# A four-layer graph network: node statistics of two units per instruction, one multiplied scale, and one coefficient product on GpSimd

**Profiler page.** The page is one execution under the profiler, slowest core; times in us unless marked ns, Lnnn a source line. Parts: engine busy times, 40 slices in busy tenths (PEclk is TensorE's granted clock), DMA queues, the critical chain, the costliest instruction groups (busy, mean ns, idle before and its releaser), DMA issues.

```text
span 3892.5 us, 89706 instructions
## 1 busy us (share of the span) xinstructions
PE 3206.7 (82%) x24327; PEld 2715.2 (70%) x24328; DVE 3274.6 (84%) x12083; ACT 2620.0 (67%) x6627; POOL 1822.8 (47%) x1288
## 2 busy tenths in 40 slices
PE   3484788898888889888888988888898888888898
PEld 2273667677676777767677776767777676786777
DVE  4889988989898898988889898988989888897930
ACT  2484775849667585866759586675858668594843
POOL 1172653719255272834628272552727346282720
PEclk7596889999898999989999998989999899999999
DMA  3010102011020200202021020202002020110200
GB/s 85 30 49 30 52 4 75 21 43 64 15 77 6 74 28 31 71 12 75 16 64 33 31 66 14 77 12 68 29 31 71 9 77 17 47 39 9 65 1 22
DMA packets 142473, 159.52 MB, mean 41 GB/s; under 512 B 12720, under 2 KB 100400, under 8 KB 142128
## 3 DMA queue, kind: packets, MB, share of 16 engines
q1 hardware_dynamic: 142128, 155.57, 13.3%
HBM read 142.94 MB, written 12.58 MB: 40 GB/s over the span
## 4 chain that ended last, share of the span: by engine, by line
PE 24%; issue 23%; POOL 23%; ACT 13%; DVE 13%; DVEq 1%; POOLq 1%; ACTq 1%; DMA 0%; SPq 0%
POOL v_z L570 16%; PE n_bank_c L1619 7%; POOL v_prstd L577 5%; PE n_bank_d L1636 4%; PE n_bank_d L1637 4%; PE n_bank_d L1633 3%; ACT v_diag L777 2%; ACT v_rows L815 2%; PE n_bank_b L1694 2%; PE n_bank_c L1615 1%; PE n_bank_a L1504 1%; DVE v_normed L1182 1%; ACT v_pair L880 1%; ACT v_junk L679 1%; DVE v_tangent L1332 1%
## 5 line engine op out<-in xcount | busy, mean ns | idle before, releaser
L570 POOL TENSOR_TENSOR v_z<-v_z,all_bc_L_gnn_be 128x512 f32<-128x512 f32 x620 | 787.5, 1271 | 84.1 <-DVE v_z L1136 74.6
L777 ACT ACTIVATE v_diag<-all_ident,v_value 128x128 f32<-128x128 f32 x2480 | 754.0, 386 | 0.3
L1535 PE MATMUL n_bank_d<-v_diag,v_msg 128*128 128x128 f32 x4960 | 630.9, 281 | 46.0 <-ACT v_msg L772 23.3
L577 POOL TENSOR_TENSOR v_prstd<-v_pvar,all_neg_half 128x8 f32<-128x8 f32 x310 | 511.5, 1650 | 268.0 <-DVE v_pvar L1129 238.1
L1535 PEld LDWEIGHTS n_bank_d<-v_diag,v_msg 128*128 128x128 f32 x4960 | 587.1, 194 | 54.2 <-issue 27.9
L1619 PE MATMUL n_bank_c<-all_l_wsd,v_fT 128*128 128x256 f32 x1792 | 455.8, 397 | 0.0
L1526 PE MATMUL n_bank_b<-v_parts,v_onehot 128*128 128x128 f16 x4960 | 343.7, 227 | 124.7 <-ACT n_bank_b L726 124.6
L721 ACT ACTIVATE v_fT<-n_bank_d,all_l_c 128x256 f32<-128x256 f32 x256 | 119.7, 473 | 460.8 <-PE n_bank_d L1637 460.6
L1526 PEld LDWEIGHTS n_bank_b<-v_parts,v_onehot 128*128 128x128 f16 x4960 | 296.8, 101 | 173.9 <-ACT n_bank_b L726 162.5
L1526 PE MATMUL n_bank_c<-v_parts,v_onehot 128*128 128x128 f16 x4960 | 340.5, 225 | 83.8 <-ACT n_bank_c L726 83.6
L1619 PEld LDWEIGHTS n_bank_c<-all_l_wsd,v_fT 128*128 128x128 f32 x1792 | 359.1, 200 | 69.1 <-issue 0.5
(11 more groups left out here) (278 smaller groups left out, 6672.0 us busy)
## 6 DMA issues: line engine op xcount, KB each, us to landing
v_spread<-slot_rows SPq DMA_DIRECT2D x310, 256.0 KB, 3.2
v_adj_l<-in_adj SPq DMA_DIRECT2D x128, 256.0 KB, 4.2
v_adj_x<-in_adj SPq DMA_DIRECT2D x64, 256.0 KB, 3.8
v_ring<-in_x SPq DMA_DIRECT2D x16, 512.0 KB, 5.8
out_x<-v_xout SPq DMA_DIRECT2D x64, 128.0 KB, 1.9
slot_rows<-v_indexT SPq DMA_DIRECT2D x16, 256.0 KB, 2.0
w_wu<-in_L_gnn_wu SPq DMA_DIRECT2D x4, 192.0 KB, 2.5
all_W<-in_L_gnn_W SPq DMA_DIRECT2D x2, 128.0 KB, 4.3
```

The lines of the kernel that those rows point to most:

```text
L570: nc.gpsimd.tensor_tensor(z[par][:, units], z[par][:, units], wide(bc["L2_gnn_be1"])[:, units], ALU.add).then_inc(sem["z_ready"], 1)
L577: nc.gpsimd.tensor_tensor(prstd[:, par], pvar[:], minus_half, ALU.pow).then_inc(sem["prstd_ready"], 1)
L777: ins = nc.scalar.activation(diag[par][:, u], ident[:], ACT.Copy, scale=value[:, u, bass.ds(slot, 1)])
L1535: ins = nc.tensor.matmul(ps_agg[:, u // NB, (u % NB) * P:(u % NB + 1) * P], msg[par][:, u], diag[par][:, u], start=False, stop=False, skip ...
```

**Starting point.**

| before | |
|---|---|
| median of 3 runs | 3895.19 us (3886.22 to 3901.16) |
| profiled execution | 3894.31 us, span 3892.5 us |
| mean granted clock of TensorE | 0.908 of full speed |
| busy PE / DVE / ACT / POOL | 3206.7 / 3274.6 / 2620.0 / 1822.8 us |
| GpSimd lines in the chain of waits | L570 16%, L577 5% of the span |
| one slot stage, one mixed stage of a full group | 85.5 us, 146.5 us (1104 to 1189.5, 1189.5 to 1336) |
| DVE L987 and L1040, BATCH_NORM_STATS2, 128x128 to 128x6 | 640 times, 279 to 280 ns each |
| DVE L1144, BATCH_NORM_STATS2 over two units in PSUM | 1240 times, 421 ns each |
| DVE L990 and L1045, BATCH_NORM_AGGREGATE | 640 times, 153 to 154 ns each |
| DVE L1008 v_normed, L1015 v_hn | 128 times each, 591 (x104) or 428 ns (x24), and 531 ns |
| DVE L1302 and L1306, passes over the coefficients | 64 times each, 687 ns each |
| DVE L1288 and L1298, subtraction of the same shape | 64 times each, 1366 ns and 687 ns |

**Computes.**

```python
def _layernorm(x, axis=-1, eps=1e-5):
    m = jnp.mean(x, axis=axis, keepdims=True)
    v = jnp.var(x, axis=axis, keepdims=True)
    return (x - m) / jnp.sqrt(v + eps)

def _L0_gnn_ref(x, adj, W, b):
    in_degrees = jnp.sum(jnp.abs(adj), axis=-1)
    norm = jnp.power(in_degrees + EPS, -0.5)[..., None]
    support = jnp.matmul(x, W)
    out = jnp.einsum('bmn,bnh->bmh', adj, support * norm) * norm
    return jax.nn.elu(out + b)

# layer 1, for every pair of nodes
    sub = mobius_add(-p1, p2, c)
    sn = _norm(sub)
    lam = 2.0 / jnp.maximum(1.0 - c * _sqnorm(p1), MIN_NORM)
    x_local = 2.0 / sc / lam * _atanh(sc * sn) * sub / sn
    att = jax.nn.sigmoid(left[:, :, None] + right[:, None, :] + att_b) * adj
    support_t = jnp.einsum('bij,bijd->bid', att, x_local)

# layer 2, for every pair of nodes
    msg = gelu(_layernorm(m_j + m_i + b1, g1, be1))
    agg = jnp.einsum('bijo,bij->bio', msg, adjacency)
    updated = _layernorm(jnp.concatenate([node_features, agg], axis=-1) @ W2 + b2, g2, be2)

# the network
    h = jnp.maximum(_layernorm(x, axis=-1), 0.0)
    x = x + _L0_gnn_ref(h, adj, ...)
    h = jnp.maximum(_layernorm(x, axis=-1), 0.0)
    x = x + _L1_gnn_ref(h, adj, ...)
    h = jnp.maximum(_layernorm(x, axis=-1), 0.0)
    x = x + _L2_gnn_ref(h, adj, ...)
    h = jnp.maximum(_layernorm(x, axis=-1), 0.0)
    x = x + _L3_gnn_ref(h, adj, ...)
```

**Change tried.**

- A set of node statistics was eight BATCH_NORM_STATS2, a drain and eight BATCH_NORM_AGGREGATE. It is now four BATCH_NORM_STATS2, each over two units whose features are read alternately, so that the even and the odd statistics of the instruction are those of one unit each. Mean and sum of squared deviations are used as they come out, with the factor 1/128 put into the instruction that adds epsilon. The kernel has five sets in a mixed stage.
- Layer 0 multiplied by `rstd` in one step and by `norm` in the next. The two are multiplied first, into `both`; then come the normalisation with `both` and a maximum with 0 over two units per instruction. The normalisation moves from ahead of `scale_adjacency` to where the second step stood.
- The coefficients were two passes on VectorE, by `total` and by `gate`. GpSimd now multiplies `total` and `gate`, and VectorE makes one pass.

```diff
--- before.py
+++ after.py
...
@@ -623,9 +622,13 @@
                 if u:
                     pool.wait_ge(sem["mv3_ready"], g + 1)
                     pool.sem_inc(keep["held"], 1)
-                    nc.gpsimd.tensor_scalar(var3[:], mv3[:, :, 1], LN_EPS, 1.0, ALU.add, ALU.mult).then_inc(sem["var3_ready"], 1)
+                    nc.gpsimd.tensor_scalar(var3[:], mv3[:, :, 2], 1.0 / D, LN_EPS, ALU.mult, ALU.add).then_inc(sem["var3_ready"], 1)
                     pool.wait_ge(sem["var3_ready"], g + 1)
                     nc.gpsimd.tensor_tensor(rstd3[:], var3[:], minus_half, ALU.pow).then_inc(sem["rstd3_ready"], 1)
+                if l1:
+                    for b in range(GB):
+                        pool.wait_ge(sem["coef_ready"], done + (b + 1))
+                        nc.gpsimd.tensor_tensor(gate[:, b], total[:, b], gate[:, b], ALU.mult).then_inc(sem["weight_ready"], 1)
                 if l1:
                     pool.wait_ge(sem["norm2_ready"], a + 1)
                     nc.gpsimd.tensor_tensor(small["norm1"][:], small["norm2c"][:], half[:], ALU.pow).then_inc(sem["norm1_ready"], 1)
@@ -982,38 +985,37 @@
                         v.tensor_tensor(whole[:, two], whole[:, two], part[:, t, two], ALU.subtract)
                         dve.drain()
 
-            def layernorm_sums(xg, stat, mean_var):
-                for u in range(UNITS):
-                    v.bn_stats(stat[:, u], xg[:, u])
-                dve.drain()
-                for u in range(UNITS):
-                    ins = v.bn_aggr(mean_var[:, u], stat[:, u])
+            def layernorm_sums(xg, stat):
+                for q in range(UNITS // 2):
+                    ins = v.bn_stats(stat[:, 2 * q:2 * q + 2].rearrange("p u c -> p (u c)"),
+                                     xg[:, 2 * q:2 * q + 2].rearrange("p u d -> p d u"))
                 return ins
+
+            def spread_of(stat, var_):
+                return v.tensor_scalar(var_[:], stat[:, :, 2], 1.0 / D, LN_EPS, ALU.mult, ALU.add)
 
             def layer0_stats(z_):
                 dve.wait_ge(x_in, z_ * 16 + 16)
                 dve.sem_inc(keep["held"], 1)
-                layernorm_sums(nodes(z_), stats, mv0)
+                layernorm_sums(nodes(z_), mv0)
                 dve.drain()
-                v.tensor_scalar(var[:], mv0[:, :, 1], LN_EPS, None, ALU.add).then_inc(sem["var0_ready"], 1)
+                spread_of(mv0, var).then_inc(sem["var0_ready"], 1)
 
             def layer0_eps(z_):
                 dve.wait_ge(sem["degree_ready"], z_ + 1)
                 v.tensor_scalar(degree_eps[:], degree[:], L0_EPS, None, ALU.add).then_inc(sem["eps_ready"], 1)
 
-            def layer0_normed(z_):
+            def layer0_scaled(z_):
                 dve.wait_ge(sem["rstd0_ready"], z_ + 1)
+                dve.wait_ge(sem["norm_ready"], z_ + 1)
+                v.tensor_tensor(both[:], rstd[:], norm[:], ALU.mult)
+                dve.drain()
                 xg = nodes(z_)
                 for u in range(UNITS):
-                    v.tensor_scalar(normed[:, u], xg[:, u], mv0[:, u, 0:1], rstd[:, u:u + 1], ALU.subtract, ALU.mult)
+                    v.tensor_scalar(normed[:, u], xg[:, u], mv0[:, u, 1:2], both[:, u:u + 1], ALU.subtract, ALU.mult)
                 dve.drain()
-
-            def layer0_scaled(z_):
-                dve.wait_ge(sem["norm_ready"], z_ + 1)
                 for b in range(GB):
-                    for u in range(b * NB, (b + 1) * NB):
-                        ins = v.tensor_scalar(hn[:, u], normed[:, u], 0.0, norm[:, u:u + 1], ALU.max, ALU.mult)
-                    ins.then_inc(sem["hn_ready"], 1)
+                    v.tensor_scalar(hn[:, of(b)], normed[:, of(b)], 0.0, None, ALU.max).then_inc(sem["hn_ready"], 1)
 
             def layer0_z(z_):
                 for b in range(GB):
@@ -1036,15 +1038,11 @@
                         .then_inc(sem["x0_ready"], 1)
                 dve.wait_ge(sem["x0_ready"], z_ * GB + GB)
                 dve.sem_inc(keep["held"], 1)
-                for u in range(UNITS):
-                    v.bn_stats(stats[:, u], xg[:, u])
+                layernorm_sums(xg, mv)
                 dve.drain()
 
             def layer0_variance(z_):
-                for u in range(UNITS):
-                    v.bn_aggr(mv[:, u], stats[:, u])
-                dve.drain()
-                v.tensor_scalar(var[:], mv[:, :, 1], LN_EPS, None, ALU.add).then_inc(sem["var1_ready"], 1)
+                spread_of(mv, var).then_inc(sem["var1_ready"], 1)
 
             def needed_slots(a):
                 dve.wait_ge(sem["signed"], a * (2 * UNITS) + 2 * UNITS)
@@ -1093,15 +1091,15 @@
                 eight(full, False)
 
             def node_stats(a):
-                layernorm_sums(nodes(a), nstats, nmv)
+                layernorm_sums(nodes(a), nmv)
                 dve.drain()
-                v.tensor_scalar(nvar[:], nmv[:, :, 1], LN_EPS, None, ALU.add).then_inc(sem["nvar_ready"], 1)
+                spread_of(nmv, nvar).then_inc(sem["nvar_ready"], 1)
 
             def normalise_nodes(a):
                 xg = nodes(a)
                 dve.wait_ge(sem["nrstd_ready"], a + 1)
                 for u in range(UNITS):
-                    ins = v.tensor_scalar(normed[:, u], xg[:, u], nmv[:, u, 0:1], nrstd[:, u:u + 1], ALU.subtract, ALU.mult)
+                    ins = v.tensor_scalar(normed[:, u], xg[:, u], nmv[:, u, 1:2], nrstd[:, u:u + 1], ALU.subtract, ALU.mult)
                     if u % HALF == HALF - 1:
                         ins.then_inc(sem["normed_ready"], 1)
 
@@ -1228,14 +1226,14 @@
                     v.tensor_tensor(upd[:], flat_agg.rearrange("p (u d) -> p u d", u=UNITS), wide(bc["L2_gnn_b2"]),
                                     ALU.add).then_inc(sem["upd_read"], 1)
                     dve.drain()
-                    layernorm_sums(upd, nstats, nmv)
-                    dve.drain()
-                    v.tensor_scalar(nvar[:], nmv[:, :, 1], LN_EPS, None, ALU.add).then_inc(sem["upd_var_ready"], 1)
+                    layernorm_sums(upd, nmv)
+                    dve.drain()
+                    spread_of(nmv, nvar).then_inc(sem["upd_var_ready"], 1)
 
                 def update_normed():
                     dve.wait_ge(sem["upd_rstd_ready"], g + 1)
                     for i in range(UNITS):
-                        v.tensor_scalar(unormed[:, i], upd[:, i], nmv[:, i, 0:1], nrstd[:, i:i + 1], ALU.subtract, ALU.mult)
+                        v.tensor_scalar(unormed[:, i], upd[:, i], nmv[:, i, 1:2], nrstd[:, i:i + 1], ALU.subtract, ALU.mult)
                     dve.drain()
                     v.tensor_tensor(scaled[:], unormed[:], wide(bc["L2_gnn_g2"]), ALU.mult).then_inc(sem["upd_scaled"], 1)
 
@@ -1245,14 +1243,14 @@
                     v.tensor_tensor(xg, xg, scaled[:], ALU.add).then_inc(sem["x2_ready"], 1)
                     dve.wait_ge(sem["x2_ready"], g + 1)
                     dve.sem_inc(keep["held"], 1)
-                    layernorm_sums(xg, nstats, mv3).then_inc(sem["mv3_ready"], 1)
+                    layernorm_sums(xg, mv3).then_inc(sem["mv3_ready"], 1)
 
                 def last_normed(units):
                     xg = nodes(g)
                     flat = h3[:].rearrange("p b k d -> p (b k) d")
                     dve.wait_ge(sem["rstd3_ready"], g + 1)
                     for i in units:
-                        v.tensor_scalar(flat[:, i], xg[:, i], mv3[:, i, 0:1], rstd3[:, i:i + 1], ALU.subtract, ALU.mult)
+                        v.tensor_scalar(flat[:, i], xg[:, i], mv3[:, i, 1:2], rstd3[:, i:i + 1], ALU.subtract, ALU.mult)
 
                 def last_features():
                     dve.drain()
@@ -1298,12 +1296,9 @@
                         v.tensor_tensor(pair[:, b, 0], pair[:, b, 0], pair[:, b, 1], ALU.subtract)
                     dve.drain()
                     for b in range(GB):
-                        dve.wait_ge(sem["coef_ready"], a * GB + (b + 1))
-                        v.scalar_tensor_tensor(total[:, b], pair[:, b, 0], 0.5, total[:, b], ALU.mult, ALU.mult)
-                    dve.drain()
-                    for b in range(GB):
-                        dve.wait_ge(sem["gated"], a * GB + (b + 1))
-                        v.tensor_tensor(pair[:, b, 0], total[:, b], gate[:, b], ALU.mult).then_inc(sem["c_ready"], 1)
+                        dve.wait_ge(sem["weight_ready"], a * GB + (b + 1))
+                        v.scalar_tensor_tensor(pair[:, b, 0], pair[:, b, 0], 0.5, gate[:, b], ALU.mult, ALU.mult)\
+                            .then_inc(sem["c_ready"], 1)
 
                 def tangents():
                     for b in range(GB):
@@ -1399,8 +1394,6 @@
                     clamp_norms(1)
                 if u:
                     update_normed()
-                if l0:
-                    layer0_normed(z_)
                 if l3:
                     scale_adjacency(0)
                     scale_adjacency(1)
@@ -1462,7 +1455,7 @@
                 if l1:
```

(17 more changed lines are left out.)

**Estimate beforehand.** GpSimd leads the slot stage; VectorE, ScalarE and TensorE take turns in the mixed stage. Path terms sum to about 2.0 us, 2.2 with small gains, over 15 full groups 33 us: 3861 us, range 3835 to 3889.

**Effect.** Run time went down by 1.5%.

The changed kernel takes 3833.09 us (median of 4 runs, 3831.1 to 3834.59) against 3892.12 us before (4 runs, 3886.22 to 3901.16): ratio 0.9847, 95% interval 0.9828 to 0.9866, or 59 us less. It is faster, as forecast, but the gain is nearly twice the 34 us that the prediction gave it, and the time lies 2 us under the stated range.

The account below looks back on a forecast made before the run.

Parts of the forecast that it names:

- the last set: Statistics before the slots, awaited by TensorE's last transposes: 0.4 to 0.8 us, as a ScalarE table load ends there too.
- 0.2 us: Set inside VectorE's 15 us on the chain after 1293 us: only its statistics pass is on the path, 0.2 us.
- The first set: Statistics at the mixed stage's start, ahead of the norm ScalarE waits for: 1.0 us a group on the path.
- The slot stage: Stage alternating with the mixed stage: left alone by the change, GpSimd leading its chain of waits; no gain named there.
- The coefficient pass: One VectorE pass of 2.5 us removed ahead of a wait for ScalarE's exponential: gives nothing by itself.
- The rival: GpSimd's products slow VectorE's slot search: 3.1 us eats the gain, 5.1 us stall gives 3924 us; slower given chance 0.05.
- VectorE's saving: Work removed from VectorE by statistics, layer 0 scaling and coefficients: some 10 us of 123 per group, little on the path.

**Why the prediction was right in direction and too small.**

**The main cause.** The kernel gained 59 us (ratio 0.9847). The largest part comes from the end of the mixed stage, where TensorE waits for VectorE's normalised nodes before its last transposes. This wait was 1.7 us and is 0.3 us. It saves twice. VectorE reaches the node statistics' end 1.3 us sooner after the move of layer 1 (0.94 us of removed work, and 0.35 us of a pause of VectorE that has gone from there), and TensorE no longer falls to half clock behind the wait, which is worth another 1.3 us. Together that is 2.6 of 3.7 us a group. With the statistics ahead of the slots alone changed, one set of five, the kernel took 3846.2 us (ratio 0.9884), 46 of the 59 us. With TensorE merely kept busy through the wait by products of zeros, and nothing removed, the time from the transposes to the slots fell by 1.63 us a group and the kernel took 3882.31 us (0.9976).

**The step that failed: the last set was put at 0.4 to 0.8 us a group.** The prediction saw that TensorE waits there, and capped the gain by a table load of ScalarE that ends at the same time. (Its terms on the path, 1.0, 0.6 in the middle and 0.2 us, make 1.8 and not the 2.0 that it gives; that is small beside the miss.) The cap is there: in the group shown, relative to the start of its stage, ScalarE's first copy behind the load came 0.9 us earlier while the transposes came 1.7 us earlier. What it left out is how TensorE runs after a wait. The trace of the kernel before already held the evidence: the four transposes behind the wait of 1.71 us took 0.66 us and the next four 1.11 us, and the granted clock of that stretch was 0.66. The Trainium skill, "TensorE: Matmul & The Clock Gate", section "HAM oscillation — how this bites in real kernels", tells of matmul streams broken by waits that run at the lower clock afterwards. The traces agree, with 3.4 us at 1.2 GHz a group in all twelve groups read before, and none after; the waits in the section's example last 3 to 5 us, while here 1.7 us was enough. The term measured 2.6 us. It also left out VectorE's pause of 0.42 us ahead of the aggregations of that set, which the trace of the kernel before shows.

**A step in the time, not a slope.** The prediction added its terms. They don't add: the set ahead of the slots alone gave 46 us, all the rest without it 46 us (3846.46 us, ratio 0.9883), both together 59 us. Each half alone brings the wait under the length at which the clock fell in these runs, the second one by luck: nothing was removed at that place, but VectorE's pause ahead of the aggregations was gone, and the transposes came 0.35 us sooner after the move. As to the clock, it fell behind waits of 1.7 to 1.9 us (in all twelve groups of the kernel before, and in eleven of twelve with the coefficient product alone; why the twelfth kept full clock is open), and not behind waits of 1.2 us or less. Three statistics instructions added back, 0.6 us a group, moved the wait from 1.2 to 1.8 us and cost about 30 us (3877.0 us after 3846.46, ratio 0.9955 after 0.9883), three times their own 9 us. The first set alone, far ahead of that wait, took 3849.72 us (ratio 0.9885), also because the pause was gone and the wait 1.2 us. So the step explains the half-clock stretch, but in these two kernels no removed instruction explains why the wait fell below it.

**The first set, 1.0 us on the path: right at its own place.** The set ahead of the norm that ScalarE waits for let the logarithm start 0.94 us sooner. Alone it let the logarithm start 1.32 us sooner, a vanished pause of VectorE included, and carried 0.94 us to layer 1's move. In the full change only 0.43 us of it is left there. Between 27 us after the group's start and ScalarE's logarithms of the pairs TensorE spent 11.7 us a group at half clock, 10.5 us before. In the five groups after with an extra stretch of 3.4 us there the move came 118.7 us after the group's start, in the other seven 117.4. That this took back the half microsecond is the likely reading and was not isolated: the kernel before has four such slow groups of its own, for the most part with a longer stretch further ahead.

**The slot stage, 0.7 us a group, was left out.** The instructions there are unchanged. In six of twelve groups before, TensorE's half-clock stretch at the entry of the stage lasted about 10 us, and the fourth and fifth power of GpSimd came 5.2 and 5.5 us after the one before them, instead of 4.4. After, one group of twelve has so long a stretch. Almost the whole 0.7 us comes from the four groups where it shrank from 10 to 3.4 us: their slot stage is 1.7 to 1.9 us shorter, that of the others differs by 0.65 us at most. How long it lasts varies from group to group within one execution, so this part is an observation, not a shown effect of the change: filling TensorE's wait made the slot stage 0.38 us longer instead.

**The coefficient pass gives nothing: right.** It ended ahead of a wait for ScalarE's exponential, which grew from 0.43 to 2.29 us in the group read. With the coefficients changed alone the kernel took 3886.92 us (ratio 0.9994, 0.9983 to 1.0005).

**The rival, a search slowed by GpSimd: did not happen.** The prediction carried over to it what four subtractions suffer beside GpSimd, 1366 ns each instead of 687. The search instructions kept their time beside the products (MAX8 411 ns before and 410 with the product alone; the 24 of 384 that ran wholly beside a product took 420). The Trainium skill, "SBUF — State Buffer", section "Who interferes with whom", says that VectorE's tensor_tensor with both inputs in SBUF contends with GpSimd's reads, and that an instruction with at most one SBUF input, outside the two-port modes, does not. The traces agree: the subtractions read two operands from SBUF and doubled, while MAX8 reads one and kept its time. The subtractions' price was thus no guide for this one.

**VectorE's saving, some 10 us a group, was nearly right**: 8.7 us. A paired instruction from SBUF costs what it cost from PSUM (418 and 421 ns). The product of the two scales, 128 x 8, took 1.23 us in 13 of its 16 executions, where others of its size take 0.17 us. Each of the 13 began 0.06 to 0.07 us after one of GpSimd's gate products of 1.27 us and ended with it, which fits the same rule; the three with no GpSimd product beside them took 0.15 to 0.17 us.

**What to carry to other kernels.**

Where TensorE waits between two dense stretches, look at the granted clock and at the duration of equal instructions ahead of and behind the wait: the wait's price may be its length and a stretch at half clock on top. Such a price is a step. Work that shortens the wait past it is overpaid once, a second saving at the same place is not, and three small instructions put back can cost three times their length. Before a gain is credited to the instructions removed, look for idle time without a releaser at the same place: here 0.35 us of it went along with them, and in two of the experiments it went although nothing was removed there. Price a clash of VectorE and GpSimd by the operands of the very instruction, not by its neighbour's row.

**What the runs showed of the hardware.**

- TensorE's full clock held through waits of 0.1 to 1.2 us ahead of the last transposes and fell to half for 3.4 us a group behind waits of 1.7 to 1.9 us, in 35 of 36 groups; in one stage it fell behind 1.61 us. The price was 1.6 us a group, measured by filling the wait.
- VectorE paused 0.42 us ahead of one aggregation in 13 groups of the kernel before (5.5 us in the group's row), waiting for nothing that the trace shows. With four statistics instructions in place of sixteen at the head of the same loop body, the pause at this place was gone, and the transposes came 0.35 us sooner; with one pass of the coefficients taken out it stood four instructions later (0.43 us). What the pause is wasn't isolated; it came and went with the list of VectorE's instructions, not with any wait.
- BATCH_NORM_STATS2 over two interleaved units takes 418 to 421 ns, from SBUF and from PSUM, against 280 ns for one unit and 154 ns more for its aggregation.
